# First stage in a new order: statistics a block ahead, Q, K and V between the transposes, key slots moved

## The diff under test

VectorE takes the statistics of block t before it normalises block t - 1; it normalises only three quarters of a block, and ScalarE the last quarter (`Identity` with scale and bias). `xn_tm` holds three half blocks, not two; `lnst`, `lnag` and the root are double. A table of jobs spreads K, V and the V transposes of a pair, and Q of heads 0 and 1 in pieces of 256 tokens, over the eight transpose groups of the next pair of blocks; those of the last pair, and two of the eight Q pieces, come behind the last transposes. The panel of head 0 is asked for when the first block of x has landed, Wkv when the second has, the panel of head 1 when the fifth has.

The other core's blocks are put in other slots: slot 8 + i holds block 2i - 1 (half 0) or 2i (half 1), so none of them needs a mask, and which tiles and query blocks stay is worked out from the new distances (`block_live`, unchanged). VectorE's masks and the softmax reciprocals of the unit before are interleaved in another order.

```diff
 def chrono_k(half, kb):
-    return 2 * kb + half if kb < 8 else 2 * (kb - 8) + 1 - half
+    return 2 * kb + half if kb < 8 else (2 * (kb - 8) - 1 + half) % NT
...
-                diag = kb % 8 - 4 * r
+                diag = kb - 4 * r
...
-def build_masks(half):
-    own = np.triu(np.ones((128, 128), dtype=np.float32))
-    other = np.full((128, 128), float(half), dtype=np.float32)
-    return np.concatenate([own, other], axis=1)
+def build_masks():
+    return np.triu(np.ones((128, 128), dtype=np.float32))
...
+        stage_jobs = {
+            1: [("q", 0, 0)],
+            2: [("kv", 0), ("q", 0, 1), ("vt", 0)],
+            3: [("kv", 1), ("vt", 1), ("kv", 2), ("vt", 2)],
+            4: [("kv", 3), ("vt", 3), ("q", 0, 2)],
+            5: [("kv", 4), ("vt", 4), ("q", 0, 3)],
+            6: [("kv", 5), ("vt", 5), ("q", 1, 0)],
+            7: [("kv", 6), ("vt", 6), ("q", 1, 1)],
+            8: [("kv", 7), ("q", 1, 2), ("vt", 7), ("q", 1, 3)],
+        }
+        def job_matmuls(job):
+            return {"kv": 64, "q": 32, "vt": 2}[job[0]]
...
         def gpsimd_program(e):
+            e.memset(eps[:], 1e-5).then_inc(sem["eps"], 1)
             e.memset(ones[:], 1.0).then_inc(sem["ones"], 1)
             e.dma_start(out=ident[:], in_=ident_d).then_inc(sem["ident"], 16)
+            e.wait_ge(sem["xld0"], 16)
+            e.dma_start(out=ring[0][:], in_=panel_source(0)).then_inc(sem["ring0"], 16)
+            e.wait_ge(sem["xld1"], 16)
             e.dma_start(out=wkv[:], in_=wkv_d).then_inc(sem["wkv"], 16)
             e.dma_start(out=masks[:], in_=masks_d).then_inc(sem["masks"], 16)
-            e.dma_start(out=ring[0][:], in_=panel_source(0)).then_inc(sem["ring0"], 16)
+            e.wait_ge(sem["xld2"], 2 * 16)
+            e.dma_start(out=ring[1][:], in_=panel_source(1)).then_inc(sem["ring1"], 16)
 
             e.wait_ge(sem["xn"], 32)
-            for n in range(1, 96):
+            e.wait_ge(sem["xnq"], 16)
+            for n in range(2, 96):
                 if n >= RING:
                     m = n - RING
-                    if m < 32:
-                        e.wait_ge(sem["qmm"], 2 * (m + 1))
+                    if m < 2:
+                        e.wait_ge(sem["q0mm"], 4 * (m + 1))
+                    elif m < 32:
+                        e.wait_ge(sem["qmm"], 2 * (m - 1))
                     elif m % 2 == 0:
                         e.wait_ge(sem["fmm"], (m - 32) // 2 + 1)
...
 
 
         def vector_program(e):
-            for t in range(NT):
-                b3 = t % 3
+            def statistics(t):
+                b3, b2 = t % 3, t % 2
                 e.wait_ge(sem[f"xld{b3}"], (t // 3 + 1) * 16)
-                if t >= 1:
-                    e.wait_ge(sem["xn"], 2 * t)
+                if t >= 2:
+                    e.wait_ge(sem["rcp"], t - 1)
                 for c in range(8):
-                    ins = e.bn_stats(lnst[:, c * 6:(c + 1) * 6],
+                    ins = e.bn_stats(lnst[:, b2 * 48 + c * 6:b2 * 48 + (c + 1) * 6],
                                      xblk[:, b3 * D + c * 512:b3 * D + (c + 1) * 512])
                 ins.then_inc(sem["bn"], 1)
                 e.wait_ge(sem["bn"], 2 * t + 1)
-                e.bn_aggr(lnag[:], lnst[:]).then_inc(sem["bn"], 1)
-                e.wait_ge(sem["bn"], 2 * t + 2)
-                e.tensor_copy(lnmv[:, 0:1], lnag[:, 0:1])
-                e.tensor_scalar(lnmv[:, 1:2], lnag[:, 1:2], 1e-5, None, ALU.add).then_inc(sem["var"], 1)
+                if t >= 2:
+                    e.wait_ge(sem["xn"], 2 * (t - 1))
+                    e.wait_ge(sem["nmr"], t - 1)
+                e.bn_aggr(lnag[:, 2 * b2:2 * b2 + 2], lnst[:, b2 * 48:(b2 + 1) * 48]).then_inc(sem["bn"], 1)
+            def inverse_deviation(t):
                 e.wait_ge(sem["std"], t + 1)
-                e.reciprocal(lnmv[:, 3:4], lnmv[:, 2:3]).then_inc(sem["rcp"], 1)
+                e.reciprocal(lnsd[:, 2 + t % 2:3 + t % 2], lnsd[:, t % 2:t % 2 + 1]).then_inc(sem["rcp"], 1)
+                e.wait_ge(sem["rcp"], t + 1)
+                if t >= 2:
+                    e.wait_ge(sem["xnq"], t - 1)
+                e.tensor_scalar(lnnm[:, t % 2:t % 2 + 1], lnag[:, t % 2 * 2:t % 2 * 2 + 1],
+                                lnsd[:, 2 + t % 2:3 + t % 2], -1.0, ALU.mult, ALU.mult).then_inc(sem["nmr"], 1)
+            def apply(t):
                 e.wait_ge(sem["rcp"], t + 1)
                 for f in range(2):
                     hb = 2 * t + f
-                    if hb >= 2:
-                        e.wait_ge(sem["xtr"], 2 * (hb - 1))
-                    e.tensor_scalar(xn_tm[:, f * 2048:(f + 1) * 2048],
-                                    xblk[:, b3 * D + f * 2048:b3 * D + (f + 1) * 2048],
-                                    lnmv[:, 0:1], lnmv[:, 3:4], ALU.subtract, ALU.mult).then_inc(sem["xn"], 1)
+                    if hb >= 3:
+                        e.wait_ge(sem["xtr"], 2 * (hb - 2))
+                    n = 2048 if f == 0 else 1024
+                    e.tensor_scalar(xn_tm[:, hb % 3 * 2048:hb % 3 * 2048 + n],
+                                    xblk[:, t % 3 * D + f * 2048:t % 3 * D + f * 2048 + n],
+                                    lnag[:, t % 2 * 2:t % 2 * 2 + 1], lnsd[:, 2 + t % 2:3 + t % 2],
+                                    ALU.subtract, ALU.mult).then_inc(sem["xn"], 1)
+            for t in range(2):
+                statistics(t)
+                inverse_deviation(t)
+                if t == 0:
+                    apply(0)
+            for t in range(2, NT):
+                statistics(t)
+                apply(t - 1)
+                inverse_deviation(t)
+            apply(NT - 1)
...
-                m0 = 0 if t["kb"] < 8 else 128
-                e.tensor_tensor(expb[:, c0:c0 + 128], expb[:, c0:c0 + 128], masks[:, m0:m0 + 128],
+                e.tensor_tensor(expb[:, c0:c0 + 128], expb[:, c0:c0 + 128], masks[:],
                                 ALU.mult).then_inc(sem["mask"], 1)
...
                 masked = [t for t in TILES[unit["first"]:unit["last"] + 1] if t["diag"] is not None]
-                n_plain = unit["last"] + 1 - unit["first"] - len(masked)
-                if u >= 1 and n_plain > LAG:
-                    for k in range(4):
-                        reciprocal_part(u - 1, k)
-                    normalize(u - 1)
+                done = 0 if u >= 1 else 5
+                for t in masked:
+                    while done < min(t["T"] - unit["first"] - LAG, 5):
+                        if done < 4:
+                            reciprocal_part(u - 1, done)
+                        else:
+                            normalize(u - 1)
+                        done += 1
+                    mask_tile(t)
+                while done < 5:
+                    if done < 4:
+                        reciprocal_part(u - 1, done)
+                    else:
+                        normalize(u - 1)
+                    done += 1
                 if u in (61, 63):
                     dequant((u - 61) // 2)
-                for i, t in enumerate(masked):
-                    mask_tile(t)
-                    if u >= 1 and n_plain <= LAG:
-                        if 2 <= i <= 5:
-                            reciprocal_part(u - 1, i - 2)
-                        if i == 6:
-                            normalize(u - 1)
...
+            def root(t):
+                e.wait_ge(sem["bn"], 2 * t + 2)
+                if t >= 2:
+                    e.wait_ge(sem["rcp"], t - 1)
+                    e.wait_ge(sem["nmr"], t - 1)
+                e.activation(lnsd[:, t % 2:t % 2 + 1], lnag[:, t % 2 * 2 + 1:t % 2 * 2 + 2], AF.Sqrt,
+                             bias=eps[:, 0:1]).then_inc(sem["std"], 1)
+            def apply_last_quarter(t):
+                hb = 2 * t + 1
+                e.wait_ge(sem["nmr"], t + 1)
+                if hb >= 3:
+                    e.wait_ge(sem["xtr"], 2 * (hb - 2))
+                e.activation(xn_tm[:, hb % 3 * 2048 + 1024:(hb % 3 + 1) * 2048],
+                             xblk[:, t % 3 * D + 3072:(t % 3 + 1) * D], AF.Identity,
+                             bias=lnnm[:, t % 2:t % 2 + 1],
+                             scale=lnsd[:, 2 + t % 2:3 + t % 2]).then_inc(sem["xnq"], 1)
+            def q0_evac(job):
+                n, (_, h, pair) = q0_jobs.index(job), job
+                e.wait_ge(sem["q0mm"], n + 1)
+                e.mul(qat[:, h * 1024 + pair * 256:h * 1024 + (pair + 1) * 256],
+                      ps_q[:, n % 2 * 512:n % 2 * 512 + 256], ATT_SCALE).then_inc(sem["q0ev"], 1)
+            def stage_evacs(t, g):
+                for job, _, after in stage_share(t, g):
+                    if after == job_matmuls(job):
+                        if job[0] == "kv":
+                            kv_evac(job[1])
+                        elif job[0] == "vt":
+                            v_evac(job[1])
+                        else:
+                            q0_evac(job)
...
```

(181 more changed lines are left out.)

## What the kernel has to compute

```python
x = hidden_states                                # [4, 2048, 4096] f32
xn = layernorm(x)                                # over the last axis, eps 1e-5
q = (xn @ Wq) -> 32 heads of 128;  k, v = xn @ Wkv   # one K and one V head of 128 for all 32
s = q k^T / sqrt(128) + slope[h] * (pos_k - pos_q)   # ALiBi, causal; slope[h] = 2 ** (-(h+1)/4)
attn = (softmax(s) @ v) @ Wo
W = (w_q - 128) * scales                         # 4096 x 4096, one scale for 32 inputs
out = x + attn + xn @ W.T
```

## Where the time went without the edit

| what | value |
|---|---|
| time, median of 3 runs | 1892.8 us (1891.38 to 1930.04) |
| the profiled execution | 1890.85 us, span 1888.9 us |
| PE / DVE / ACT busy, share of the span | 93% / 36% / 27% |
| chain that ended last, by engine | PE 89%, DVE 4%, ACT 2%, DMA 2%, issue 2% |
| 0 to 231 us | the first stage, up to the last V transpose |
| 231 to 259 us | Q of heads 0 and 1 |
| 259 to 994 us | attention |
| 994 us to the end | the output matmuls |
| 25 to 50 us | DMA engines 0.99 busy, VectorE 16.39 of 25 us |

### Its profile

How to read it: one execution, slowest core, us unless ns; L and a number is a source line. 1 busy time by engine, 2 the same in 40 slices (tenths; PEclk the granted TensorE clock), 3 DMA queues, 4 the chain that set the end, 5 groups by cost and what they waited for, 6 DMA issues and landing times.

```text
span 1888.9 us, 26551 instructions; the slowest of 8 cores (1885.9 to 1888.9 us)
## 1 busy us (share of the span) xinstructions
PE 1758.3 (93%) x9447; PEld 892.8 (47%) x9447; DVE 673.6 (36%) x1152; ACT 511.1 (27%) x1017; POOL 52.8 (3%) x104
## 2 busy tenths in 40 slices
PE   3455699999999999999989999999999999999999
PEld 2444545555555545445534444444444444444444
DVE  4666325555444444444463112212212221221220
ACT  2333235556655555555560000000000000000000
POOL 0000000000000000000000000000000000000000
PEclk9777799999999999999999999999999999999999
DMA  9634442232222211222213565555556556555640
GB/s 234 228 151 168 74 87 57 53 61 46 46 45 46 45 35 34 46 45 46 45 23 71 111 136 115 100 128 117 109 116 132 117 99 130 115 109 118 128 100 23
DMA packets 30651, 174.20 MB, mean 92 GB/s; under 512 B 3520, under 2 KB 7744, under 8 KB 16064
## 3 DMA queue, kind: packets, MB, share of 16 engines
q0 software_dynamic: 14256, 102.87, 31.9%
q1 hardware_dynamic: 16272, 69.65, 10.0%
HBM read 258.58 MB, written 16.78 MB: 146 GB/s over the span
## 4 chain that ended last, share of the span: by engine, by line
PE 89%; DVE 4%; ACT 2%; DMA 2%; issue 2%; DVEq 0%; ACTq 0%; SPq 0%
PE ps_o L551 23%; PE ps_o L560 23%; PE ps_q L493 23%; PE ps_av L522 5%; PE ps_sum L522 5%; PE ps_sc L506 5%; DMA xblk<-x 2%; DVE lnst L282 2%; PE psA_k L461 2%; PE psA_v L461 1%; DVE xn_tm L297 1%; ACT expb L416 1%; PE psA_tr L446 1%; ACT xnt_o L393 1%; ACT xnt L393 0%
## 5 line engine op out<-in xcount | busy, mean ns | idle before, releaser
L493 PE MATMUL ps_q<-xnt,ring_s 128*128 128x512 bf16 x2048 | 550.5, 379 | 0.7 <-ACT vt L378 0.7
L416 ACT ACTIVATE expb<-ps_sc,bias_s 128x128 bf16<-128x128 f32 (+3 forms) x847 | 404.8, 495 | 293.0 <-PE ps_sc L506 285.9
L560 PE MATMUL ps_o<-qat,ring_s 128*128 128x512 bf16 x2048 | 447.2, 379 | 0.0
L551 PE MATMUL ps_o<-xnt,ring_s 128*128 128x512 bf16 x2048 | 447.2, 379 | 0.0
L551 PEld LDWEIGHTS ps_o<-xnt,ring_s 128*128 128x128 bf16 x2048 | 200.6, 98 | 241.2
L560 PEld LDWEIGHTS ps_o<-qat,ring_s 128*128 128x128 bf16 x2048 | 200.1, 98 | 241.9
L361 DVE TENSOR_TENSOR outst<-ps_o,xt_s 128x512 f32<-128x512 f32 x64 | 41.2, 686 | 709.8 <-PE ps_o L560 709.8
L493 PEld LDWEIGHTS ps_q<-xnt,ring_s 128*128 128x128 bf16 x2048 | 194.0, 98 | 153.0 <-issue 0.9
L307 DVE RECIPROCAL recb<-ps_sum 128x128 f32<-128x128 f32 x256 | 231.6, 933 | 46.4 <-PE ps_sum L522 46.4
L320 DVE TENSOR_TENSOR expb<-expb,masks_s 128x128 bf16<-128x128 bf16 x512 | 109.0, 214 | 366.6 <-ACT expb L416 362.8
L522 PE MATMUL ps_av<-expb,vt 128*128 128x128 bf16 (+3 forms) x775 | 219.5, 296 | 12.2 <-DVE expb L320 11.8
(11 more groups left out here) (35 smaller groups left out, 309.0 us busy)
## 6 DMA issues: line engine op xcount, KB each, us to landing
xblk<-x SPq DMA_DIRECT2D x16, 2048.0 KB, 10.3
ring_s<-wq POOLq DMA_DIRECT2D x32, 1024.0 KB, 9.0
ring_s<-wqi POOLq DMA_DIRECT2D x32, 1024.0 KB, 11.5
ring_s<-wo POOLq DMA_DIRECT2D x32, 1024.0 KB, 8.9
xt_s<-xt SPq DMA_DIRECT2D x32, 512.0 KB, 12.0
out<-outst SPq DMA_DIRECT2D x32, 512.0 KB, 11.5
wkv_s<-wkv POOLq DMA_DIRECT2D x1, 2048.0 KB, 32.5
scl<-scales SPq DMA_DIRECT2D x32, 64.0 KB, 11.2
```

The lines of the kernel that those rows point to most:

```text
L416: ins = e.activation(expb[:, T % ESLOTS * 512 + a * 128:T % ESLOTS * 512 + b * 128], ps_sc[:, T % 2 * 512 + a * 128:T % 2 * 512 + b * 128] ...
L493: ins = e.matmul(ps_q[:, c * 512:(c + 1) * 512], ring[h % RING][:, dt * 128:(dt + 1) * 128], xnt[:, dt * 1024 + c * 512:dt * 1024 + (c + 1 ...
L551: ins = e.matmul(ps_o[:, p0 + c * 512:p0 + (c + 1) * 512], ring[nf % RING][:, dt * 128:(dt + 1) * 128], xnt[:, dt * 1024 + c * 512:dt * 10 ...
L560: ins = e.matmul(ps_o[:, p0 + c * 512:p0 + (c + 1) * 512], ring[no % RING][:, h * 128:(h + 1) * 128], qat[:, h * 1024 + c * 512:h * 1024 + ...
```

## Forecast, written ahead of the run

The first stage was to go by its busiest engine, VectorE, at 8.8 us a block with handovers; 1892.8 - 72 (first stage) - 14 (attention's blocks) - 3 (mask waits) = 1804 us, range 1782 to 1832.

## Measured

New time over old: 0.9666, so faster.

The kernel now takes 1835.62 us (median of 4 runs). The ratio to the kernel before is 0.9666, with a 95% interval of 0.9569 to 0.9763: faster, by less than was forecast. Some executions of either kernel are slower, with the cores of one half of the chip granted a lower clock (here one of the four, 2021.68 us; the others took 1835.29 to 1835.86 us), and no ratio counts them. The kernel before took 1891.38 to 1912.66 us in the runs that the ratio counts; seven later runs of it have a median of 1891.47 us, which would make the ratio 0.970. 1804 us was predicted, with a range of 1782 to 1832.

A forecast was written before the change was run, and what follows sets the result against it.

The forecast's parts named there:

- first stage: Stage before attention: last K, V and Q pieces end at 187 us, where attention began at 259, so 72 us are gained.
- attention's blocks: Attention: some 83 blocks over 15 heads, each in three matmuls, drop out at 55 ns apiece, 13.7 us.
- waits for masks: Attention: half the masks go, and perhaps 3 us of TensorE's waits for them.
- attention's mechanism: Attention: new slots make one diagonal of query and key blocks per steep head underflow in both halves, 13.7 us less.
- what was to set the first stage: First stage: goes by its busiest engine, VectorE at 8 us per block against TensorE's 7.5 us at full clock.
- 8.8 us a block: First stage: the period taken per block with the handovers, over VectorE's 8 us of work.
- the end of the stage: End of first stage: 13 periods make 166 us, the last apply and transposes 172.
- 15 blocks from 53 to 231 us: First stage of the kernel before: engines take turns, 178/15 = 11.9 us per block.
- 13 periods from 52 us: First stage: about three blocks' statistics are done by 52 us, then 13 periods make 166.
- the start and the last jobs: First stage: three blocks' statistics done by 52 us; at its end the last K, V and two Q pieces take 15.
- The rival that was named, a clock held at half: First stage: TensorE at half clock, 15 us a block, ending about 260 us; 1878 us in all; within 2% had chance 0.04.

## Looking back

### Why the prediction was wrong in size

**What was forecast.** 1892.8 - 72 (first stage) - 14 (attention's blocks) - 3 (waits for masks) = 1804 us. The direction was right, and so was attention's mechanism; what was to set the first stage was not. The kernel took 1835.6 us, outside the range of 1782 to 1832.

**The main cause: x's buffers, not an engine, set the first stage.** The prediction said that after the change the stage goes by its busiest engine, VectorE with 8 us of work a block, and took 8.8 us a block, 0.8 of it for the handovers between engines. That step failed. VectorE's work was sized rightly (7.8 us where nothing is missing), but the blocks came 11.1 us apart: of the 40 us that this is above its work over 12 periods, it waited 30.0 us for loads of x, in nine waits, and 9.0 us for ScalarE's root. (The 57.6 us on the page have 27.6 us of the start with them.) A block is read twice, by the statistics and by the normalising. With the statistics one block ahead, each block stays in its buffer while the next one's statistics run, and ScalarE's quarter, placed behind two of four copies, keeps it 5.8 us longer on the mean (SyncE, which issues the loads, waited 63.8 us for it in 11 waits). With three buffers only two blocks pass per turn, and a turn was 23.9 us where it was followed: load 9.1, statistics 4.9, and the rest until the quarter's end. With a fourth buffer (and, to make room for it, head 1's panel not loaded in the stage and V and head 1's Q computed from other weights, as many matmuls) the period was 8.6 us, VectorE waited for x no more once block 4 had come (58.5 us), and the kernel took 1805.6 us, close to what was predicted for three. With three buffers and only the quarter moved ahead of the copies the period was 9.7 us, the waits for x behind the start were 15.3 us and not 30.0, and the kernel took 1815.7 us. The period cost 24 us of the stage's shortfall: 13 blocks from the start of block 3's statistics to the end of block 15's took 189.6 - 51.2 = 138.4 us, not 114.

**A second term, missed: the end of the stage.** It was taken that 6 us after the last statistics the last transposes are done. They were done 21.4 us after (189.6 to 211.0 us). TensorE has 19.31 us of work in that stretch, at the full clock: 80 transposes, two and a half blocks, are 6.1 us of it, and nearly all the rest is K, V and Q, put between them. That is 15 us. 24 + 15 = 39 us, and the first score came at 225.9 and not at 187. Being a block ahead is part of it: with the statistics put back behind the normalising, 29.8 us passed from the last statistics to the first score, against 36.3, and 21 had been predicted.

**What was read wrongly of the kernel before.** The prediction counted 15 blocks from 53 to 231 us, 11.9 us each. But it is block 3 whose statistics start at 53 us, and block 15's start at 206.82:

```profile
52.97 4.85 DVE L282 BATCH_NORM_STATS2 lnst<-xblk 128x6 f32<-128x512 f32 x8 [3.19 <-DMA xblk<-x]
...
206.82 4.84 DVE L282 BATCH_NORM_STATS2 lnst<-xblk 128x6 f32<-128x512 f32 x8
```

```profile
L291 DVE RECIPROCAL lnmv<-lnmv 128x1 f32<-128x1 f32 x16 | 2.6, 164 | 54.3 <-ACT lnmv L382 54.3
```

The period before was (206.82 - 52.97)/12 = 12.8 us, so the change took 1.7 us off it. The last line is from the groups up to 330 us: VectorE waited 54.3 us for ScalarE's root before it could normalise, and the same wait is 14.7 us in the kernel after. The statistics ahead did what they were meant to; waits for x took the place of most of what it saved. The sum was not hurt by the miscount, since it goes by 13 periods from 52 us.

**Right: the start and the last jobs.** 52 us were taken for the start (51.2 measured) and 15 for the last K, V and two pieces of Q (14.9 measured, 211.0 to 225.9).

**Right: attention, by nearly its size.** 83 blocks of 128 columns in three matmuls each, 55 ns a piece, gave 13.7 us, and 3 were added for the masks: 17 in all. The count of 83 is what the profiles show. Attention became 22.0 us shorter. With the old slots put back alone it was 736.2 us on the slowest core, against 719.5 with the new and 741.5 before: 16.7 us are the slots', blocks and half of the masks together (some 15.5 on the seven other cores). 5.3 us stay when the slots are undone (some 7 on the others). In that kernel TensorE waits 6.6 us for masks, against 11.8 before, so the new order of masks and reciprocals on VectorE is their likely source; no run undid that order alone. All in all the wait went from 11.8 to 4.0 us, 7.8 saved where 3 had been supposed. The new order was part of the change, but the sum gave it no term.

**The rival that was named, a clock held at half, did not come.** The mean granted clock was 0.84 from 51 to 190 us, between its two levels (half and full, 1.2 and 2.4 GHz), and rose by itself from 0.87 to 0.97 (60 to 170 us) with four buffers. It followed the waits: from 144 to 154 us it was full, then TensorE stood idle for 6.12 us until VectorE had normalised, and from 160 to 165 us it was 0.63. The low clock did add a little to the loop: there eight transposes and twelve matmuls of 256 columns took 1.01 and 2.56 us, at the full clock 0.61 and 1.47, so 1.5 us of the turn of 23.9.

**How it could have been read beforehand.** The page before gave 10.3 us from a load's issue to its landing, and the diff gave the wait that issues it: block t + 2's load waits for block t - 1's quarter, which stands behind block t's statistics. 10.3 + 4.9 + 0.5 + 2.0 and, as an estimate, 2 us for the quarter's handover are 19.7 us for two blocks: 9.9 us a block, already above the 8.8 taken. (4.9 us are the statistics, 0.5 the aggregation behind them, 2.0 three quarters of the 2.60 us of normalising.) The Trainium skill names the pattern: "Perfetto Trace Analysis", section "Optimization Strategy", says that the same gap, repeating on the engine that should be saturated, can mean there is too little SBUF or PSUM for the next tile. The trace agrees: VectorE has gaps of 4.82 and 4.26 us ahead of the statistics at 153.81 and 176.96 us, two of nine such gaps behind the start, and none after 58.5 us with a fourth buffer.

### What to carry to other kernels

When a reader of a buffer is moved ahead, count the loop anew: from a load's issue through all that must happen until its buffer, or the one it displaces, is free, divided by the number of blocks that pass in it. That quotient stands as a bound beside each engine's work per block; the period is at least the largest of them (8.6 us with four buffers, where VectorE's work was 7.8). And where several engines share the use of a block, put the part that frees its buffer first in the slow engine's order: that one move was worth 20 us here. At the end of a pipelined stage add the blocks still in flight, with all the work that stands between their pieces.

### What the runs showed of the hardware

A low granted clock of TensorE went with its waits: 0.86 with the statistics not ahead, 0.87 in the kernel after, 0.95 with the quarter first, 0.97 with four buffers, all from 60 to 170 us, while its busy time there rose from 79.74 and 76.58 to 84.60 and 91.12 us. What it cost is seen in the same eight transposes: 1.01 us behind a wait (at 160.72 us in the kernel after) and 0.61 us when TensorE had been kept busy:

```profile
128.32 0.61 PE L559 MATMUL psA_tr<-ident_s,xn_tm 128*128 128x128 bf16 x8
```

So a shorter wait was paid back twice, once as the wait and once as faster matmuls. One load of x landed in a median of 8.6 us in the kernel after and in 10.0 with four buffers (60 to 200 us), where a load was issued every 9.2 us (58.00 to 141.22 us) and not every 11.3 (63.15 to 175.90 us): with the loads closer together each took longer, and still the stage was shorter. What lengthened them no run shows.
